# The first phase reads x also by columns, two sets of norms change their arithmetic, and the order of work is new: a four-network graph kernel on one core

### What is the reference?

```python
def layernorm(x): return (x - mean(x)) / sqrt(var(x) + 1e-5)
# L0: attention of 8 heads under the adjacency mask
q, k, v = heads(x @ Wq), heads(x @ Wk), heads(x @ Wv)
x = layernorm(x + relu(merge(softmax(mask(q @ k.T / sqrt(32))) @ v)) @ Wo)
# L1: additive attention, softmax over axis 1
Wh = x @ W;  e = leaky(Wh @ a1 + (Wh @ a2).T)
x = layernorm(x + leaky(softmax(mask(e), axis=1) @ Wh))
# L2: bilinear attention
h = x @ W.T + b
x = layernorm(x + elu(softmax(mask(h @ attn @ h.T)) @ h))
# L3: three layers with a feed-forward part of width 1024, its own input y = x
for l in range(3):
    s = leaky(y @ wi[l] + (y @ wj[l]).T + ab[l])
    h = layernorm(y + softmax(mask(s)) @ y) * g1[l] + beta1[l]
    y = layernorm(h + gelu(h @ W1[l] + b1[l]) @ W2[l] + b2[l]) * g2[l] + beta2[l]
x = layernorm(x + y)
```

### What was edited?

- The host passes a second copy of x, transposed (`x_cols`). In L0, a DMA brings a tile's columns into a new buffer `xraw`, and the high and low parts are made from it. The eight TensorE transposes of a tile (`pe_xt`, L611 by way of L537) go, with their waits on bank 4. The rows of x are still loaded, for the residual sum.
- The weight preparation uses banks 5, 6 and 7 in place of 0, 1, 2 and 3. The wait for the biases (`biased`) moves from L0's scores to L1's product of tile 0, and the wait for `coled` leaves L0's values.
- The norm after L2 and the norm after L3 (`n2`) no longer use `bn_stats` and `bn_aggr` on VectorE. VectorE's residual sum also gives the row sums (`accum_out`), a small operation makes the mean, and ScalarE squares the centred rows with a running sum (four 128x256 activations a tile), from which VectorE makes the variance.
- `START`, `DUE` and `EXTRA` hold new numbers for every engine; `OWN` stays empty.

```diff
 START = (
-    (15.04, 51.20, 87.27, 123.30, 159.15, 194.94, 230.85, 266.71, 302.73, 338.59, 374.58, 410.58, 446.33, 482.09, 518.03, 553.46),
...
+    (-4.21, 30.24, 64.68, 98.75, 132.82, 167.19, 201.63, 236.08, 270.53, 304.97, 339.42, 373.87, 408.53, 442.97, 477.42, 511.65),
...
-    "w_tensor": (32.57, 45.48, 45.48, 45.48, 45.48, 45.48, 45.48, 45.48),
+    "w_tensor": (1.61, 16.24, 30.23, 36.06, 39.79, 45.48, 49.14, 53.35),
...
+        xraw = sb("xraw", [P, KC, R])
...
+        sq = xraw[:, :, :].rearrange("p k r -> p (k r)").rearrange("p (t d) -> p t d", t=TT)
...
-                    pe.matmul(bank[:, 0, j * D:(j + 1) * D], m[:, 1, o, j * P:(j + 1) * P], m[:, 0, o, :],
+                    pe.matmul(bank[:, 5, j * D:(j + 1) * D], m[:, 1, o, j * P:(j + 1) * P], m[:, 0, o, :],
...
-                    ins = pe.matmul(bank[:, 2, l * FC + f:l * FC + f + 1], stage[u % 2][:, f * P:(f + 1) * P], col[:, c:c + 1],
+                    ins = pe.matmul(bank[:, 7, l * FC + f:l * FC + f + 1], stage[u % 2][:, f * P:(f + 1) * P], col[:, c:c + 1],
...
+        def dve_mean(dve, nm, i, done):
+
+            dve.wait_ge(*done)
+            if i:
+                dve.wait_ge(*nm.shift.at(i - 1, 1))
+            dve.tensor_scalar(nm.mv[:, :, 0], nm.stat[:, :, 0], -1.0 / D, None, ALU.mult).then_inc(nm.mean.sem, 1)
+
+        def act_squares(act, nm, i, src, out):
+
+            act.wait_ge(*nm.mean.at(i, 1))
+            for t in range(TT):
+                act.activation(out[:, t, :], src[:, t, :], ACT.Square, bias=nm.mv[:, t, 0:1], accum_out=nm.mv[:, t, 1:2]).then_inc(nm.av.sem, 1)
+                if t % 2 and t < TT - 1:
+                    yield
+
+        def dve_variance(dve, nm, i):
+            dve.wait_ge(*nm.av.at(i, TT))
+            dve.tensor_scalar(nm.ve[:, :], nm.mv[:, :, 1], 1.0 / D, EPS, ALU.mult, ALU.add).then_inc(nm.ready.sem, 1)
...
-            for k in range(KC):
-                yield
-                if k:
-                    pe.wait_ge(*l0["xt_lo"].at(i, 1))
-                else:
-                    pe.wait_ge(*xf_at(i))
-                    if i:
-                        pe.wait_ge(*l0["k_sb"].at(i - 1, 2))
-                    else:
-                        pe.wait_ge(made, 1)
-                pe_xt(pe, xf(i), 4, k).then_inc(l0["xt_ps"].sem, 1)
             for o in range(KC):
                 yield
                 if o:
                     pe.wait_ge(*l0["q_sb"].at(i, 1))
                 else:
                     pe.wait_ge(*l0["xt_lo"].at(i, 2))
-                    if i == 0:
+                    if i:
+                        pe.wait_ge(*l0["k_sb"].at(i - 1, 2))
+                    else:
                         pe.wait_ge(w_lo, 1)
                 cols(WQ, o).then_inc(l0["q_ps"].sem, 1)
...
-                    pe.wait_ge(coled, 1)
...
-                pe.wait_ge(biased, 1)
...
-                act.wait_ge(*l0["xt_ps"].at(i, k + 1))
+                act.wait_ge(*l0["xt_in"].at(i, 16))
                 if i:
                     act.wait_ge(*l0["v_ps"].at(i - 1, 2))
-                act_hi(act, xth[0], 4, k).then_inc(l0["xt_hi"].sem, 1)
+                act.activation(xth[0][:, k, :], xraw[:, k, :], ACT.Copy).then_inc(l0["xt_hi"].sem, 1)
...
-                dve_lo(dve, xtl[0], xth[0], 4, k).then_inc(l0["xt_lo"].sem, 1)
+                dve.tensor_tensor(xtl[0][:, k, :], xraw[:, k, :], f32(xth[0][:, k, :]), ALU.subtract).then_inc(l0["xt_lo"].sem, 1)
...
+                sp.wait_ge(*l0["xt_lo"].at(i - 1, 2))
+            sp.dma_start(xraw[:, :, :], x_cols[:, i * R:(i + 1) * R].rearrange("(k p) r -> p k r", p=P)).then_inc(l0["xt_in"].sem, 16)
...
+                        pe.wait_ge(biased, 1)
...
+            yield from act_squares(act, n2, i, xf(i), ey)
...
-            dve.scalar_tensor_tensor(out=u[:, :, :].rearrange("p t d -> p (t d)"), in0=ey.rearrange("p t d -> p (t d)"), scalar=1.0,
-                                     in1=ry.rearrange("p t d -> p (t d)"), op0=ALU.min, op1=ALU.add).then_inc(l2["u"].sem, 1)
-            yield
-            yield from dve_stats(dve, n2, i, u, lambda t: l2["u"].at(i, 1))
-            yield
-            dve_shift(dve, n2, i)
+            for h in range(2):
+                yield
+                if h == 0:
+                    dve.wait_ge(*l2["v"].at(i, 1))
+                    if i:
+                        dve.wait_ge(*n2.mean.at(i - 1, 1))
+                for t in (2 * h, 2 * h + 1):
+                    ins = dve.scalar_tensor_tensor(out=u[:, t, :], in0=ey[:, t, :], scalar=1.0, in1=ry[:, t, :],
+                                                   op0=ALU.min, op1=ALU.add, accum_out=n2.stat[:, t, 0:1])
+            ins.then_inc(l2["u"].sem, 1)
+            dve_mean(dve, n2, i, l2["u"].at(i, 1))
+            yield
+            dve_variance(dve, n2, i)
+            yield
+            dve_shift(dve, n2, i, 1.0)
...
-            dve.tensor_tensor(u2, u2, x3, ALU.add).then_inc(ly["u3"].sem, 1)
-            yield
-            yield from dve_stats(dve, n2, G + i, u2, lambda t: ly["u3"].at(i, 1))
-            yield
-            dve_shift(dve, n2, G + i)
+            dve.wait_ge(*n2.mean.at(G + i - 1, 1))
+            for t in range(TT):
+                ins = dve.scalar_tensor_tensor(out=u2[:, t, :], in0=u2[:, t, :], scalar=1.0, in1=x3[:, t, :],
+                                               op0=ALU.mult, op1=ALU.add, accum_out=n2.stat[:, t, 0:1])
+                if t == 1:
+                    yield
+            ins.then_inc(ly["u3"].sem, 1)
+            dve_mean(dve, n2, G + i, ly["u3"].at(i, 1))
+            yield
+            dve_variance(dve, n2, G + i)
+            yield
+            dve_shift(dve, n2, G + i, 1.0)
 
         def tail_scalar(act, i):
             u2 = u2_[i % 2]
+            yield
+            act.wait_ge(*n2.av.at(G + i - 1, TT))
+            yield from act_squares(act, n2, G + i, u2, sq)
...
+        "x_cols": x.reshape(B * n, d).T,
```

More of the change, by code:

```diff
@@ L89 @@
     "scalar": (
[8 rows of a table removed]
[8 rows of a table added]
     ),
     "vector": (
[8 rows of a table removed]
[8 rows of a table added]
     ),
     "gpsimd": (
[L110 to L115, removed]
+        (2.99, 63.53),
+        (94.20, 100.96),
+        (137.96, 158.00),
+        (-37.73, 37.40, 56.71, 59.47, 89.43),
+        (-21.35, 33.45, 49.40, 52.21, 83.17),
+        (98.83,),
     ),
     "sync": (
-        (-2.47, 15.09, 36.61),
+        (-36.07, -2.73, -1.42, 37.69),
         (),
[L120 to L123, removed]
+        (160.71,),
+        (-43.60, -41.74, 22.72, 100.67),
+        (-46.16, -46.16, 7.96, 68.01),
+        (103.97,),
     ),
@@ L140, with gnn_kernel @@
 EXTRA = {
[L141 to L148, removed]
-    "w_tensor": (32.57, 45.48, 45.48, 45.48, 45.48, 45.48, 45.48, 45.48),
+    "w_sync": (-40.29, -40.29, -5.84, -5.84, -5.84, 28.60, 28.60, 28.60, 28.60, 62.67, 131.11, 155.89, 224.78, 259.22, 697.43, 697.43, 697.43, 697.43, 1146.31,
+         1171.90, 1197.21, 1222.67),
+    "r_sync": (28.60, 637.90, 739.42),
+    "w_gpsimd": (-1.23,),
+    "w_scalar": (-7.96, -7.96, 13.63, 13.63, 111.64, 162.93, 214.58, 266.78, 697.27, 697.27, 697.27, 697.27, 1149.80, 1175.26, 1200.16, 1226.16),
+    "w_vector": (-7.25, -7.25, -7.25, 27.20, 27.20, 113.72, 164.15, 216.57, 267.49, 698.46, 698.46, 698.46, 698.46, 1147.49, 1174.64, 1200.10, 1228.19),
+    "b_vector": (55.91,),
+    "r_vector": (624.64, 745.75),
+    "w_tensor": (1.61, 16.24, 30.23, 36.06, 39.79, 45.48, 49.14, 53.35),
 }
-def gnn_kernel(nc, x, adj, w_small, w1, w2, cols, rows, prep_rows, out):
+def gnn_kernel(nc, x, x_cols, adj, w_small, w1, w2, cols, rows, prep_rows, out):
     G = x.shape[0] // R
@@ L226, in __init__ @@
                 self.st = Signal(sem(f"{name}_st"), TT)
+                self.mean = Signal(sem(f"{name}_mean"), 1)
                 self.av = Signal(sem(f"{name}_av"), TT)
@@ L236, in signals @@
             return {k: Signal(sem(f"{name}_{k}"), n) for k, n in per.items()}
-        l0 = signals("l0", mask=1, adjf=1, xt_ps=2, xt_hi=2, xt_lo=2, q_ps=2, v_ps=2, k_ps=2, q_sb=2, v_sb=2, k_sb=2, vsw=32,
+        l0 = signals("l0", mask=1, adjf=1, xt_in=16, xt_hi=2, xt_lo=2, q_ps=2, v_ps=2, k_ps=2, q_sb=2, v_sb=2, k_sb=2, vsw=32,
                      s_ps=1, p_max=2, p_sub=2, p_exp=2, p_sum=2, p_inv=2, p_norm=2, pt_ps=4, pt_sb=4, pv_ps=1,
@@ L389, in prep_scalar @@
                     act.wait_ge(mixed, 1)
-                    act.activation(mix_t, bank[:, 0, :], ACT.Copy).then_inc(turned, 1)
+                    act.activation(mix_t, bank[:, 5, :], ACT.Copy).then_inc(turned, 1)
                     act.wait_ge(mixed, 2)
-                    act.activation(ws_h[:, W2M, :, :].rearrange("p k n -> p (k n)"), bank[:, 3, :], ACT.Copy).then_inc(w_hi, 1)
+                    act.activation(ws_h[:, W2M, :, :].rearrange("p k n -> p (k n)"), bank[:, 6, :], ACT.Copy).then_inc(w_hi, 1)
                     continue
@@ L428, in prep_vector @@
                     dve.wait_ge(mixed, 1)
```

(41 more changed lines are left out.)

### Where does the old version spend its time?

How to read it: one execution, slowest core, us unless ns; L and a number is a source line. 1 busy time by engine, 2 the same in 40 slices (tenths; PEclk the granted TensorE clock), 3 DMA queues, 4 the chain that set the end, 5 groups by cost and what they waited for, 6 DMA issues and landing times.

```text
span 1963.9 us, 42641 instructions
## 1 busy us (share of the span) xinstructions
PE 1805.6 (92%) x16480; PEld 1570.3 (80%) x16480; DVE 1611.3 (82%) x4487; ACT 1237.0 (63%) x2144; POOL 635.7 (32%) x473
## 2 busy tenths in 40 slices
PE   5889998899998469999999999999999999999996
PEld 4777787777786348888888888888888888888885
DVE  1378888888888578888888888888898899999986
ACT  1356776766776456666666666666666567776764
POOL 0012322322322333333333333333333344444332
PEclk8899999999999679999999999999999999999998
DMA  3211211111111043222222222222221233222222
GB/s 118 74 49 48 61 47 58 50 37 58 50 37 53 28 122 97 68 63 68 71 70 71 71 84 78 68 70 71 71 73 57 81 81 91 82 76 87 79 65 65
DMA packets 148106, 134.89 MB, mean 69 GB/s; under 512 B 40256, under 2 KB 143808, under 8 KB 147776
## 3 DMA queue, kind: packets, MB, share of 16 engines
q1 hardware_dynamic: 147904, 132.17, 23.4%
HBM read 90.20 MB, written 33.55 MB: 63 GB/s over the span
## 4 chain that ended last, share of the span: by engine, by line
PE 72%; ACT 12%; DVE 8%; issue 6%; POOL 1%; DMA 1%; SPq 0%; ACTq 0%; POOLq 0%; DVEq 0%
PE bank L297 20%; PE bank L299 18%; PE bank L298 18%; PE bank L973 3%; PE bank L537 2%; PE bank L544 2%; DVE ws_l L1266 2%; ACT ur L579 1%; ACT xr L579 1%; PE bank L657 1%; ACT bank L1183 1%; PE bank L675 1%; ACT ws_h L1190 1%; PE bank L664 1%; ACT L1183 1%
## 5 line engine op out<-in xcount | busy, mean ns | idle before, releaser
L1183 ACT ACTIVATE bank<-bank,ffb 128x512 f32<-128x512 f32 x384 | 253.6, 660 | 370.7 <-PE bank L299 368.8
L297 PE MATMUL bank<-f_h,ws_h 128*128 128x256 f32 (+1 forms) x1600 | 461.3, 288 | 6.2 <-DVE ws_l L1266 2.2
L299 PE MATMUL bank<-f_h,ws_l 128*128 128x256 f32 (+1 forms) x1600 | 454.8, 284 | 0.0
L298 PE MATMUL bank<-f_l,ws_h 128*128 128x256 f32 (+1 forms) x1600 | 454.3, 284 | 0.0
L1266 DVE TENSOR_TENSOR ws_l<-bank,ws_h 128x512 fp32r<-128x512 f32 x384 | 262.1, 685 | 101.0 <-ACT ws_h L1190 100.3
L297 PE MATMUL bank<-xt_h,f_h 128*128 128x512 f32 x768 | 314.5, 409 | 9.3 <-DVE ws_l L1266 4.2
L569 POOL TENSOR_TENSOR n_rstd<-n_ve,mhalf 128x4 f32<-128x4 f32 x160 | 177.0, 1109 | 448.8 <-DVE n_ve L565 445.7
L297 PEld LDWEIGHTS bank<-f_h,ws_h 128*128 128x128 f32 x1600 | 300.4, 188 | 22.9 <-DVE f_l L551 4.7
L298 PEld LDWEIGHTS bank<-f_l,ws_h 128*128 128x128 f32 x1600 | 301.3, 188 | 14.1
L299 PEld LDWEIGHTS bank<-f_h,ws_l 128*128 128x128 f32 x1600 | 300.8, 188 | 2.7
L298 PE MATMUL bank<-xt_l,f_h 128*128 128x512 f32 x768 | 301.3, 392 | 0.0
(11 more groups left out here) (190 smaller groups left out, 3879.9 us busy)
## 6 DMA issues: line engine op xcount, KB each, us to landing
xr<-xs SPq DMA_DIRECT2D x48, 512.0 KB, 3.9
big<-xs SPq DMA_DIRECT2D x192, 128.0 KB, 3.5
stage<-w SPq DMA_DIRECT2D x18, 512.0 KB, 4.8
adji<-adj_in SPq DMA_DIRECT2D x64, 128.0 KB, 3.9
big<-big SPq DMA_DIRECT2D x32, 256.0 KB, 3.6
xs<-big SPq DMA_DIRECT2D x16, 512.0 KB, 3.3
xs<-u2b SPq DMA_DIRECT2D x16, 512.0 KB, 3.3
big<-xs SPq DMA_DIRECT2D x16, 512.0 KB, 4.4
```

What stands on the lines that cost most here:

```text
L297: pe.matmul(out_ap, lh, rh, start=first and start, stop=False, skip_group_check=True)
L298: pe.matmul(out_ap, lh, rl, start=False, stop=False, skip_group_check=True)
L299: return pe.matmul(out_ap, ll, rh, start=False, stop=last, skip_group_check=True)
L1183: act.activation(bank[:, 4 + f % 2, :], bank[:, 4 + f % 2, :], ACT.Gelu, bias=ffb[:, l * FC + f:l * FC + f + 1]).then_inc(ly["gelu"].sem, 1)
```

### How fast was the old version?

| | before |
|---|---|
| median of 3 executions | 1964.58 us (1964.1 to 1965.94) |
| profiled execution, its own time | 1965.68 us |
| profiled execution, span of the trace | 1963.9 us |
| TensorE (PE) busy | 1805.6 us, 92% |
| VectorE (DVE) busy | 1611.3 us, 82% |
| ScalarE (ACT) busy | 1237.0 us, 63% |
| GpSimd (POOL) busy | 635.7 us, 32% |

### Faster or slower?

The edit saved 3.0% of the run time.

The changed kernel takes 1907.78 us (median; 1901.51 to 1909.19) against 1965.19 us before on the same chip: a ratio of 0.9702, 95% interval 0.968 to 0.9725, some 57 us. The profiled execution took 1908.5 us, its trace spans 1906.7 us.

A forecast was written before the change was run, and what follows sets the result against it. The prediction took TensorE to set the pace in the first phase, though not alone, and to have no slack in the layers. It summed 24 + 15 + 3 = 42 us off 1964.6 us to 1922 us, between 1900 and 1948 us.

The forecast's parts named there:

- 1.6 us for each of 15 tiles: First phase: eight transposes a tile and a wait for low parts leave TensorE, shortening 15 tiles by 24 us in all.
- 15 us of the 36: Start: bias products, 17.24 us in the chain before the first key product, fall beside tile 0's softmax; 15 us gained.
- May be worth 3 us: Last layer: VectorE, busy for 356.57 of 380 us, is relieved; a gain of 3 us.
- The other side: Layers: new order and ScalarE squares delay the feed-forward by 36 us, half the first phase's gain lost; about 1980 us; slower 0.08.

### Why the time and the range held, and the reasons mostly did not

The main cause of the gain of 57 us (1965.2 to 1907.8 us) is the new order of the steps. With all operations of the change and the old numbers the kernel takes 1993.6 us; with the new numbers and preparation banks, but the removed TensorE work put back and the old statistics, it takes 1931.6 us, 36 us below the kernel before. In the trace of that last run the lead over the kernel before is 26 us at tile 2 and 35 us at tile 15, of which 11 us are lost by tile 1 of the first layer, and the middle layer brings 12 us more. The lighter operations gave the other 22 us, most of it between tiles 2 and 15, and gave them only inside the new order. One thing is not told apart: in the run at 1931.6 us the columns still came by DMA, so that the shorter way to the first products of a tile is still in its 36 us. In the old order that shorter way gave nothing (ratio 1.0006); the new order with the old way was not run.

**"1.6 us for each of 15 tiles", because eight transposes a tile leave TensorE.** The size was near (2.15 us a tile, 28 us over 13 periods), the step behind it failed. With the transposes out and the old order kept, the period went from 36.9 to 37.6 us and the time did not move (ratio 1.0006): TensorE's next steps in its fixed order were not ready (it idled for 39.8 us in 13 tiles before and for 49.9 us then), and parts of the stretch ran at the lower clock. Being busy for 109.59 of 120 us was read as setting the pace; it did not show that a shorter TensorE shortens the period. The waits seemed small, but they grow when work ahead of them goes.

In the new order a shorter TensorE does count, and there the price was too high. One transpose lasts 0.273 us, but in a row the next starts some 0.1 us behind it: eight of them added to the changed kernel made TensorE busy for 0.66 us a tile more and the period 0.72 us longer, where 1.6 to 2.2 us a tile had been read. So of the 28 us the transposes account for 9, not 24. The old statistics put back cost 0.86 us a tile, 11 us, which the prediction had at nothing, and with both undone 9 us of the 28 are left, for the order. That these add up to nearly the predicted 24 us is luck, and so is part of the whole sum: its terms were off by 4, 11 and 15 us to one side and by 14 us to the other.

What the new numbers change on TensorE in the first phase reads like this for a tile in the middle (tile 8; Q and K are query and key products, V the values, P the softmax transposes and the product with V behind them, O the output product, T the transposes that go; A0 to A5 and B0 to B7 are the steps of L1 and L2 of older tiles, and P and O are those of the tile before):

```
old: Q0 B0 A2 Q1 B1 A3 K0 B2 B3 P P A4 B4 P P B5 P K1 A5 B6 O O B7 T V V mask T A0 scores A1
new: Q0 A1 Q1 B0 A2 K0 B1 A3 P P B2 B3 A4 P P B4 B5 P K1 B6 A5 O O B7 V V mask scores A0
```

The steps of L0 follow each other as before. What moved are most steps of L1 and L2, to a later place between them, so that the scores stand right behind the mask; the numbers of the other engines are new as well. Which of the many moved steps carries how much was not tried.

**"15 us of the 36" from the bias products at the start.** Too small, 26 us came, and mostly for another reason. The block of bias products stood ahead of the second key product, not the first, which had run at 29 us, so less hung on it than the 36 us read there (kernel before: start us, us, what; the last row is the second key product):

```profile
29.18 0.47 PE L297 MATMUL bank<-xt_h,ws_h 128*128 128x512 f32 x1
...
41.14 17.24 PE L515 MATMUL bank<-col,stage 128*128 128x1 f32 x80 [0.44 <-DMA stage<-w]
58.24 0.77 PE L297 MATMUL bank<-xt_h,ws_h 128*128 128x512 f32 x1
```

Moving the bias products behind the scores of tile 0 in the old order brought tile 0 24 us forward, but tile 2 only 7 us and the time about 10 us below the kernel before. The rest of the lead came with the order of the other steps of tiles 0 and 1: with the transposes and old statistics put back in the new order, tile 2 still reached its row maxima at 104.3 us.

**"May be worth 3 us" in the layers.** Mis-sized: 18 us came there, 12 us of it in the middle layer, whose operations did not change at all, and whose steps differ only in their order: from its first GELU to that of the last layer it took 417.3 us before, 417.9 us with all new operations in the old order and 405.4 us in the new one. That TensorE was busy for 374.10 of 380 us in a later window did not show that the order had nothing to give in the layers. In the last layer 5 us came, of which the norms are 2 us (25.11 against 24.98 us a tile with the old statistics put back). The norms were worth 7 us in all (ratio 0.9739 against 0.9702), most of it in the first phase (period up by 0.86 us), where the prediction gave them nothing.

**What the sum left out.** On the way into the layers 14 us are lost again. 11 us of them lie between tiles 0 and 1 of the first layer: the new order puts all four weight units of the middle layer there, ScalarE stands behind a weight load for up to 5.8 us, VectorE behind ScalarE, and TensorE waits for the low parts that VectorE makes next, 5.2 us at the longest. Spreading the units over four tiles took this gap away (36.9 to 25.1 us) and lost the time again in tiles 2 to 4 (1915.0 us).

**The other side.** That the new order would delay the feed-forward of the layers did not happen, apart from the gap just named: from 1500 to 1880 us TensorE was busy for 379.19 of 380 us, 374.10 before, and from tile 1 on no layer took longer (377.8 and 376.9 us, 417.3 and 405.4 us, 380.0 and 374.7 us). The predicted 1922 us lies 14 us above the measured time because the gains of the start and of the layers were put 26 us too small (11 and 15) and that of the first phase 4 us, while the loss of 14 us ahead of the layers was missing.

The Trainium skill says in "PSUM — Partial Sum Buffer", section "Engine vs sequencer instructions", that ScalarE, VectorE and GpSimd take their queues strictly first in, first out and that matmuls start in program order. This case fits that: with only the ordering numbers changed, the same operations took 1993.6 or 1907.8 us.

### What carries over to other kernels?

Where several engines run fixed orders against each other, an engine that is 91% busy need not set the pace: take work off it without a new order and the time may turn into waits. Once an order has squeezed the waits out, the same work counts in full. Test a removed cost both ways, out of the old order and back into the new one; here it gave 0 us and 7 us where 24 us had been expected. Price a row of pipelined products by the distance of their starts, not by the duration of one. A change that comes with a new order is judged by a run that has the new operations and the old order, and by marks on the way that show where a gain is given back.

### What did the hardware show that was not expected?

In the first layer two VectorE operations (L1260 and, just behind it, L959) took five times as long beside GpSimd. All executions of one in the changed kernel (duration ns min/median/max):

```profile
L1260 DVE SCALAR_TENSOR_TENSOR en<-en x48: 424/425/2164, 647.9 to 1825.5; 128x256 f32<-128x256 f32 x48
```

and the slow one of them, with the GpSimd work around it, in the timeline (start us, us, engine, line):

```profile
671.27 2.16 DVE L1260 SCALAR_TENSOR_TENSOR en<-en 128x256 f32<-128x256 f32 x1
```

```profile
670.75 2.40 POOL L1347 TENSOR_TENSOR big<-ur,row 128x1024 f32<-128x1024 f32 x1
```

It ended 0.3 us behind GpSimd's 2.40 us operation. The Trainium skill, "SBUF — State Buffer", section "SBUF: two separate sides", has VectorE (with two SBUF inputs) and GpSimd exclude each other from a shared port pair for a whole instruction. This pair agrees, and no run here takes the GpSimd operation away. Beside another GpSimd operation the same VectorE operation was not held: in the last layer it ran at its usual 0.42 us while GpSimd's power of 128x4 numbers (two of them in this row) was under way.

```profile
1624.73 2.01 POOL L591 TENSOR_TENSOR n_rstd<-n_ve,mhalf 128x4 f32<-128x4 f32 x2
1625.22 0.42 DVE L1260 SCALAR_TENSOR_TENSOR en<-en 128x256 f32<-128x256 f32 x1
```

So by these rows not every GpSimd operation holds the ports for as long as it lasts.

With the old order and the transposes out, parts of the first phase ran at the lower of TensorE's two clock levels. From the row maxima of tile 2 to those of tile 15 the granted clock was 0.97 with the columns alone, so that some 6% of the stretch ran at 1.2 and not at 2.4 GHz; it was 1.00 in the kernel before and in the changed kernel. TensorE's idle time alone does not rank it: with all operations in the old order it idled for 64 of 498 us at a clock of 0.98, with the columns alone for 50 of 489 us at 0.97. What brought the clock down was not tried.
